# Grouped convolution on quads of tiles, one channel group at a time, with 16 phases on the partitions

**Profiler page.** One profiled execution on the slowest core, in us unless ns is written; L12 is line 12 of the kernel. 1 busy time (PEld: TensorE's weight loads), 2 busy tenths in 40 slices (PEclk: granted clock), 3 DMA queues, 4 the chain that ended last, 5 costly groups with the idle time before them and its releaser, 6 DMA issues.

```text
span 500.2 us, 7960 instructions
## 1 busy us (share of the span) xinstructions
PE 479.3 (96%) x2401; PEld 301.8 (60%) x2433; DVE 406.1 (81%) x837; ACT 242.8 (49%) x431; POOL 14.9 (3%) x52
## 2 busy tenths in 40 slices
PE   5979999999999999999997899999999999999996
PEld 3457777877777877788764344444444444444443
DVE  5774899779987889987768788888888888888885
ACT  2443663746655356532353554444554454444541
POOL 4020000000000000000000000000000000000000
PEclk9789999999999999999999899999999999999999
DMA  8243366234553322332110433434333442334333
GB/s 296 78 166 86 85 192 176 70 80 126 153 158 86 81 61 71 84 78 63 28 42 1 59 80 84 98 89 100 85 76 88 100 100 75 85 89 100 88 74 100
DMA packets 81560, 47.87 MB, mean 96 GB/s; under 512 B 50419, under 2 KB 74227, under 8 KB 81284
## 3 DMA queue, kind: packets, MB, share of 16 engines
q1 hardware_dynamic: 78916, 39.16, 31.5%
q10 hardware_dynamic: 2624, 8.46, 5.2%
HBM read 19.62 MB, written 8.39 MB: 56 GB/s over the span
## 4 chain that ended last, share of the span: by engine, by line
PE 91%; DVE 5%; ACT 1%; DMA 1%; issue 1%; SPq 0%; DVEq 0%; ACTq 0%
PE ps L988 29%; PE ps L904 18%; PE ps L915 14%; PE ps L1003 14%; PE ps L888 5%; PE ps L940 2%; PE ps L925 1%; PE ps L875 1%; PE ps L886 1%; PE ps L862 1%; PE ps L935 1%; PE ps L898 1%; DVE weff L646 1%; DVE region L756 1%; DMA x1p<-x_all 1%
## 5 line engine op out<-in xcount | busy, mean ns | idle before, releaser
L988 PE MATMUL ps<-up_q,zq_all 128*128 128x464 bf16 (+1 forms) x768 | 156.3, 359 | 2.6 <-DVE region L756 2.6
L988 PEld LDWEIGHTS ps<-up_q,zq_all 128*128 (+1 forms) x768 | 75.2, 98 | 79.0 <-issue 4.9
L904 PE MATMUL ps<-weff,yT 128*128 128x512 f32 x384 | 99.1, 406 | 1.5 <-DVE yT L598 1.5
L519 ACT ACTIVATE region<-ps,rowdeq 128x464 f32<-128x464 f32 (+1 forms) x96 | 60.4, 636 | 43.3 <-PE ps L988 43.3
L904 PEld LDWEIGHTS ps<-weff,yT 128*128 128x128 f32 x384 | 72.7, 189 | 14.1
L1003 PE MATMUL ps<-down_q,region 128*128 128x512 bf16 (+1 forms) x336 | 78.0, 379 | 1.5 <-DVE x_all L796 0.7
L915 PE MATMUL ps<-x1s,toep 128*128 128x512 f32 x288 | 76.3, 409 | 1.7 <-DVE x1s L675 1.7
L527 ACT ACTIVATE region<-region,gst 128x1376 f32<-128x1376 f32 x31 | 44.7, 1442 | 66.4 <-DVE gst L771 66.4
L756 DVE SCALAR_TENSOR_TENSOR region<-ps,rowdeq,region 128x464 f32<-128x464 f32 (+1 forms) x96 | 66.3, 691 | 2.2
L759 DVE TENSOR_REDUCE gmax<-region 128x1 f32<-128x464 f32 (+1 forms) x96 | 60.6, 631 | 3.3
L915 PEld LDWEIGHTS ps<-x1s,toep 128*128 128x128 f32 x288 | 51.7, 188 | 13.2 <-DVE x1s L675 2.2
(11 more groups left out here) (131 smaller groups left out, 426.8 us busy)
## 6 DMA issues: line engine op xcount, KB each, us to landing
region<-in_x SPq DMA_DIRECT2D x32, 256.0 KB, 2.8
x1p<-x_all SPq DMA_DIRECT2D x128, 64.0 KB, 2.1
out<-x_all SPq DMA_DIRECT2D x56, 128.0 KB, 1.7
x_all<-in_fw ACTq DMA_DIRECT2D x8, 688.0 KB, 4.5
x_all<-in_fw ACTq DMA_DIRECT2D x5, 512.0 KB, 4.0
x_all<-in_fT SPq DMA_DIRECT2D x1, 1024.0 KB
x_all<-in_wbT SPq DMA_DIRECT2D x1, 1024.0 KB, 7.7
out<-x_all SPq DMA_DIRECT2D x4, 256.0 KB, 2.1
```

Source lines behind the costliest of these rows:

```text
L519: nc.scalar.activation(gate[:, u, c0:c0 + width], ps[:, up_bank(k, u, c), 0:width], ACT.Silu, scale=rowdeq[:, u, 0:1]).then_inc(gate_done, 1)
L904: last = mm(o, yT[yn][:, r, :], weff[wn][:, r, :], start=False, stop=(r == PH - 1 and n == 2))
L988: last = mm(ps[:, bank + half, 0:width], zq_all[:, t, r, :], up_q[half][:, r, c0:c0 + width], start=(r == 0), stop=(r == PH - 1))
```

**Old kernel.**

| | before |
|---|---|
| median time, us | 500.16 |
| profiled execution, its own time / span, us | 501.98 / 500.2 |
| mean granted TensorE clock | 0.986 |
| PE matmul busy, us (share) | 479.3 (96%) |
| DVE busy, us (share) | 406.1 (81%) |
| ACT busy, us (share) | 242.8 (49%) |
| GpSimd busy, us (share) | 14.9 (3%) |
| chain that ended last: PE / DVE / ACT | 91% / 5% / 1% |

**Reference program.**

```python
# x: (128, 32, 512) float32
def reference(x, cond_128, fside_S_0, ...):
    # layer 0: channel mix with per-sample weights, then a 512 -> 512 linear map (base plus low rank)
    x = x + _L0_ffn_ref(_L0_cond_ref(x, cond_128, ...), W_base, b_base, enc0, enc1, coefs0, coefs1, mask0, mask1)
    # layer 1: grouped convolution over the 512 positions, then a gated feed-forward with ternary weights
    x = x + _L1_ffn_ref(_L1_cond_ref(x, cond_128, L1_cond_weight, c_weight, bias), w1, w2, w3)
    return x

def _L1_cond_ref(x, c, weight, c_weight, bias):      # 32 channels, 4 groups, 9 taps, padding 4
    out = lax.conv_general_dilated(x, weight, (1,), [(4, 4)],
                                   dimension_numbers=('NCH', 'OIH', 'NCH'), feature_group_count=4)
    return out + (c @ c_weight.T)[:, :, None] + bias[None, :, None]

def act_quant(x):                                    # one scale per row of 512 (or 1376)
    scale = 127.0 / jnp.clip(jnp.max(jnp.abs(x), axis=-1, keepdims=True), EPS, None)
    return jnp.clip(jnp.round(x * scale), -128.0, 127.0) / scale

def _L1_ffn_ref(x, w1, w2, w3):
    h = jax.nn.silu(bitlinear(x, w1)) * bitlinear(x, w3)   # 512 -> 1376, twice
    return bitlinear(h, w2)                                # 1376 -> 512
```

**Change tried.** The convolution no longer works on single tiles but on one of the four channel groups of a quad of four tiles: 32 such units instead of 32 tiles, each again 128 partitions x 512 columns. The partitions are 16 phases x 8 channels of the group. The rows of a quad go to a DRAM scratch (`spill`) and come back in the new layout (`gather`). One 128 x 128 matrix then covers all products within 16 neighbouring positions; what crosses to the 16 positions on either side comes from a stacked operand (`halo`: high and low parts of the 32 partitions at each edge, moved by four DMAs in `neighbours`). The bias is a first matmul into the same bank. The four PE transposes of the rounded z and their copy by ACT become one DVE block transpose. The high part of y is taken by ACT instead of DVE. The convolution of unit e comes 7 steps after tile e's linear map, and its last units run inside the first 8 steps of stage two. In stage two results go to a buffer `yo` and are stored from there.

```diff
-PH = 4
+PH = 16
...
+QT = 4
+QUADS = TILES // QT
...
+SPLIT, CONV, QUANT = 6, 7, 8
+DRAIN = 8
...
+            def spill(k):
                 for b in range(TB):
+                    sp.dma_start(xd[k, b].rearrange("r c m -> c r m"),
+                                 x1q[b * CH:(b + 1) * CH, k, :, :]).then_inc(spilled, 16)
+            def gather(e):
+                k, gr = divmod(e, GROUPS)
+                sp.wait_ge(spilled, 16 * TB * (k + 1))
...
+                src = xd[k].rearrange("b r (c g) m -> b r c g m", g=GROUPS)[:, :, :, gr, :].rearrange("b r c m -> (r c) b m")
+                sp.dma_start(x1p[e % 2][:].rearrange("p (b t) q -> p b (t q)", b=TB), src).then_inc(shuffled[e % 2], 16)
+            def neighbours(e):
+                sp.wait_ge(xlow_done, e + 1)
...
+                for n0, p0 in ((0, 0), (1, CH)):
+                    sp.dma_start(s[p0:p0 + CH, 0:n - 1], h[n0][0:CH, 1:n]).then_inc(halo_done[e % 2], 16)
+                for n0, p0 in ((1, 2 * CH), (0, 3 * CH)):
+                    sp.dma_start(s[p0:p0 + CH, 1:n], h[n0][P - CH:P, 0:n - 1]).then_inc(halo_done[e % 2], 16)
...
+            def high_y(t):
...
+                nc.scalar.copy(yT[0][:].rearrange("p r c -> p (r c)"), ps[:, t % 2, :]).then_inc(yhigh_done, 1)
...
+            def round_z(e):
...
                 V.tensor_scalar(zqn[:].rearrange("p s q -> p (s q)"), zs[:].rearrange("p s q -> p (s q)"),
                                 MAGIC, MAGIC, ALU.add, ALU.subtract).then_inc(zqn_done, 1)
+                dve.wait_ge(zqn_done, e + 1)
+                dst = zq_all[:, QT * k:QT * (k + 1)].rearrange("p t r (b c g) -> p b t r c g", b=TB, g=GROUPS)[:, :, :, :, :, gr]
+                V.transpose(dst, zqn[:].rearrange("p (b t) (r c) -> p b t r c", b=TB, r=KC)).then_inc(zq_done, 1)
...
+            def dve_step(t):
+                if t:
+                    residual(t - 1)
+                if 0 <= t - SPLIT:
+                    low_x1(t - SPLIT)
+                low_y(t)
+                if 0 <= t - QUANT:
+                    scale_z(t - QUANT)
+                if 0 <= t - CONV:
+                    absmax_z(t - CONV)
...
+                if 0 <= t - CONV:
+                    row_scale(t - CONV)
+                if 0 <= t - QUANT:
+                    round_z(t - QUANT)
...
-            def conv(k, d):
-                t = 4 * k + d
-                pe.wait_ge(xlow_done, t + 1)
-
-                for dq in (-1, 0, 1):
-                    s0 = 2 * PH - 1 - PH * dq
-                    for n, (wn, xn) in enumerate(((0, 0), (0, 1), (1, 0))):
-                        last = mm(ps[:, 4 + d % 2, :], toep[wn][:, s0:s0 + PH, :].rearrange("p r c -> p (r c)"),
-                                  x1s[xn][:, :, 1 + dq:1 + dq + Q], start=(dq == -1 and n == 0), stop=(dq == 1 and n == 2))
-                last.then_inc(z_mm, 1)
+            def conv(e):
...
+                mm(o, pick[:].rearrange("p r c -> p (r c)"), bias, start=True, stop=False)
+                pe.wait_ge(xlow_done, e + 1)
+                for wn, xn in ((0, 0), (0, 1), (1, 0)):
+                    mm(o, toep[wn][:, gr, :], x1s[xn][s][:, :, 1:Q + 1], start=False, stop=False)
+                pe.wait_ge(halo_done[s], 64 * (e // 2 + 1))
+                mm(o, halo_w[0][:, gr, :], halo[s][:, :, 1:Q + 1], start=False, stop=False)
+                mm(o, halo_w[1][:, gr, :], halo[s][:, :, 1:Q + 1], start=False, stop=True).then_inc(z_mm, 1)
...
+            def pe_step(t):
+                e = t - CONV
+                if e >= 0:
+                    conv(e)
+                if t + 1 < TILES:
+                    mix(t + 1)
+                ffn0(t, (0,))
...
+                if e >= 0:
+                    transpose_max(e)
+                ffn0(t, (1, 2, 3))
+                if e >= 0:
+                    spread_scale(e)
...
+            for s in range(DRAIN):
+                t = TILES + s
+                e = t - CONV
+                k, u = s // 2, s % 2
+                if e < TILES:
+                    conv(e)
+                up(k, u, 0)
+                if e < TILES:
+                    transpose_max(e)
...
+                up(k, u, 1)
+                if e < TILES:
+                    spread_scale(e)
+                up(k, u, 2)
+                if s >= 2:
+                    down(k - 1, u)
```

More of the change, by code:

```diff
@@ L39 @@
 GC = CH // GROUPS
-SLOTS = TAPS + 2 * (PH - 1)
+SEG = TB * QT
+PITCH = Q + 2
+SLOTS = 3 * PH
+EDGE = PH - TAPS // 2
 HID = 1376
@@ L102, in build @@
[L102 to L113, removed]
@@ new lines, in build @@
+        toep = [sb(f"toep{n}", [P, GROUPS, P], FP32R) for n in range(2)]
+        halo_w = [sb(f"halo_w{n}", [P, GROUPS, P], FP32R) for n in range(2)]
+        x1s = [[sb(f"x1s{n}{s}", [P, SEG, PITCH], FP32R) for s in range(2)] for n in range(2)]
+        halo = [sb(f"halo{s}", [P, SEG, PITCH], FP32R) for s in range(2)]
+        x1p = [sb(f"x1p{s}", [P, SEG, Q], FP32) for s in range(2)]
+        zs = sb("zs", [P, SEG, Q], FP32)
+        zqn = sb("zqn", [P, SEG, Q], BF16)
+        zmax = sb("zmax", [P, SEG], FP32)
@@ new lines, in build, with sb1 @@
+        mask_t = sb("mask_t", [SEG, QT], FP32)
+        rowdeq = sb("rowdeq", [P, 2, 2], FP32)
+        gmax = sb("gmax", [P, NC], FP32)
+        gst = sb("gst", [P, 2, 4], FP32)
+        with ExitStack() as first:
+            def sb1(name, shape, dt):
+                return first.enter_context(nc.sbuf_tensor(name, shape, dt))
+            weff = [sb1(f"weff{n}", [P, KC, H], FP32R) for n in range(2)]
+            yT = [sb1(f"yT{n}", [P, KC, P], FP32R) for n in range(2)]
+            xs = sb1("xs", [P, NX, KC, P], FP32)
+            rows3 = sb1("rows3", [P, QUADS * P], BF16)
+            sel = sb1("sel", [P, 4, P], BF16)
+            bb3 = sb1("bb3", [P, H], BF16)
+            ones = sb1("ones", [P, P], FP32)
@@ L206, in build @@
         w_free = sem("w_free")
-        x_loaded = [sem(f"x_loaded{s}") for s in range(U1)]
+        x_loaded = [sem(f"x_loaded{s}") for s in range(NX)]
+        spilled = sem("spilled")
         shuffled = [sem(f"shuffled{s}") for s in range(2)]
+        halo_done = [sem(f"halo_done{s}") for s in range(2)]
         yhigh_done = sem("yhigh_done")
@@ L241, in weight_parts, with parts_at @@
             return parts + [(HL, stage2[0:HL, (HK - 1) * H:HK * H], down_q[0:HL, HK - 1, :], H)]
+        def parts_at(table, t):
+            return [(w, i) for w in range(3) if table[w] for i, at in enumerate(table[w]) if at == t]
         def mix_copy(copy, oq, j):
@@ L268, in _ @@
             sp.dma_start(wb_sb, wbT).then_inc(ld_wb, 16)
-            for t in range(1, U1):
+            for t in range(1, NX):
                 sp.dma_start(xs[:, t], x[t]).then_inc(x_loaded[t], 16)
@@ L278, in _ @@
                 sp.dma_start(bb3[k:k + 1, :], part).then_inc(ld_rows, 16)
+            sp.wait_ge(ctx_done, 1)
+            for k in range(3):
+                sp.dma_start(ctx3[GC * k:GC * (k + 1), :], cxs[k]).then_inc(ld_ctx, 16)
+            sp.wait_ge(raw_zeroed, 1)
             for r in range(PH):
[L280 to L283, removed]
@@ L298, in _ @@
[L298 to L308, removed]
+                sp.dma_start(toep_raw[GC * r:GC * (r + 1), :, EDGE + r:EDGE + r + TAPS, :].rearrange("p g s c -> p g (s c)"),
+                             convw.rearrange("i g s c -> i g (s c)")).then_inc(ld_conv, 16)
@@ L310, in turn_g, with store @@
+            def store(t, half):
+                u = t % 2
+                cols = slice(half * H // 2, (half + 1) * H // 2)
+                sp.dma_start(out[t, :, cols], yo[:, u, cols]).then_inc(stored[u], 16)
             def turn_g(u):
                 sp.dma_start_transpose(hT[:, u], gq[:, u, :]).then_inc(hT_done[u], 16)
[L313 to L318, removed]
+            for t in range(TILES):
+                sp_step(t)
@@ new lines, in split_x1, with act_step @@
+            def split_x1(e):
+                s = e % 2
+                act.wait_ge(shuffled[s], 16 * (e // 2 + 1))
+                if e >= 2:
+                    act.wait_ge(z_mm, e - 1)
+                    act.wait_ge(halo_done[s], 64 * (e // 2))
+                nc.scalar.copy(x1s[0][s][:, :, 1:Q + 1], x1p[s][:]).then_inc(xhigh_done, 1)
+            def act_step(t):
+                if 0 <= t - SPLIT < TILES:
+                    split_x1(t - SPLIT)
+                if t < TILES:
+                    high_y(t)
+                for w, i in parts_at(SUM_AT, t):
+                    weight_sum(w, i)
+                for w, i in parts_at(SIGN_AT, t):
+                    weight_sign(w, i)
+                for w, i in parts_at(SIGN_AT, t - 1):
+                    if w < 2:
+                        weight_load(w + 1, i + 1)
@@ L640, in _ @@
             dve.wait_ge(ld_wb, 16)
-            for r in range(PH):
+            for r in range(KC):
                 dve.wait_ge(weff_mm, r + 1)
@@ new lines, in scale_z @@
+            def scale_z(e):
+                dve.wait_ge(srep_mm, e + 1)
```

(142 more changed lines are left out.)

706 lines of the change are left out of this document (320 added, 386 removed).

**Outcome.** Change in run time: +12.0%.

The kernel after takes 561.36 us (median of 4 runs, 559.04 to 566.4), the kernel before in the same comparison 501.45 us. The ratio is 1.120, with a 95% interval of 1.116 to 1.124: 12% slower, far outside the predicted range of 474 to 514 us. The profiled execution took 560.51 us, with a span of 558.3 us, against 501.98 and 500.2 us before.

What follows compares the result with a forecast made beforehand. It took DVE to bound stage one's convolution steps and the mixed steps, TensorE the rest of stage two: start-up 38, seven steps 35, 25 steps 164, eight mixed steps 81, 24 tiles 170, tail 3, in all 491 us, range 474 to 514.

Steps and rivals of the forecast that it cites:

- the start: Start-up of the kernel before the first steps: put at 38 us.
- the seven steps without convolution: First steps of stage one, which carry no convolution yet: 5 us each, 35 us.
- the 25 steps of stage one with convolution: Stage one's remaining steps: 6.5 us each, set by DVE with a round trip to TensorE for the scale, 164 us.
- the rest: Stage two: eight steps with the last convolution units, 81 us; 24 tiles at 7.1 us, 170; tail, 3.
- the mixed steps: Eight stage-two steps also carrying the last convolution units: DVE work 6.0 + 4.1 = 10.1 us each, 81 in all.
- 31 us less in stage one: Stage one's share of the gain; the hand-over also goes, and the eight mixed steps give back about 25 us.
- Halo transfers land late after each spill: Slower-side alternative to a slow block transpose: 0.6 us more per unit, 32 units, near 510 us; slower by over 1%: 0.24.
- The block transpose: DVE's added work per stage-one step: estimated 0.55 us; the slower-side alternative was 1.1 us with its strided destination.
- TensorE's own saving: Stage one, fewer convolution matmuls, transposes and small products: 7.0 us a tile becomes 5.5, alone saving some 50 us.

**Why the prediction was wrong.**

It said 491 us, a gain of 9; the time was 561.4 us, a loss of 60 (12.0%). Against the terms of its sum, the start and the seven steps without convolution took 81 us (73 forecast), the 25 steps of stage one with convolution 203 (164), and the rest 274 (254). The sum left out what the detour through DRAM costs and took the mixed steps as the sum of DVE's work. In its account of the gain, "31 us less in stage one" is not what its sum gives: 225 us less 35 and 164 is 26.

- **The main cause is the detour of x1 through DRAM, which the sum left out.** Every fourth step a quad of tiles, 1 MB, is written to a DRAM scratch (the spill). The sum had 25 steps of 6.5 us, priced by DVE's work alone. They took 8.1 us on average (202.9 us instead of 164), because the step after each 1 MB spill took 11.7 us against 7.0 us for the rest. The edge rows for the next convolution are moved by four transfers which have one step's time to arrive, and beside a spill they arrive late; TensorE waits for them at the head of its step, 23.5 us in all of these 25 steps, and its matmuls then run at a lower granted clock (0.76 to 0.85 in these steps). With the spill left out (and the gather reading the input instead) the kernel took 531.0 us, ratio 1.060 against 1.120: 30 of the 60 us, and the wait was 0.2 us. With the spill only issued by another engine it took 556.4 us, ratio 1.110, and TensorE still waited 16.2 us, so SyncE's line of issues is not what costs most. Whether it is the load on the DMA engines or the gather's wait for the spill's landing was not separated.
- The Trainium skill ("DMA: Bandwidth & Descriptors", section "Issuing engines are not separate DMA queues") says that transfers issued by different engines run on the same 16 DMA engines and interleave, so that another issuer saves only issue time. The trace agrees that they share: with GpSimd issuing the spill, SyncE's four halo issues, 2.4 us elsewhere, lasted 5.7 us beside it (221.8 to 227.5). That took back what SyncE was spared, 3.1 us a spill, and the gain was 5 us for eight spills.
- **"Halo transfers land late after each spill" was named as the rival, at 0.6 us a unit and 510 us.** The mechanism was right and its size was off: six steps lost 4.9 us each (70.3 us with the spill, 41.1 without), 29 us in stage one, and the transposes came on top of it rather than in its stead.
- **The block transpose was taken as 0.55 us and took 1.32 us**, 42.2 us for 32. The Trainium skill ("Vector Engine (DVE) Microarchitecture Reference", section 3.8, "The reshape front-end and per-opcode configuration") says that the transpose is pipelined to one element per cycle per lane. The trace does not bear this out for this instruction with its destination of every fourth element: it took 2.6 ns an element, the rounding of the same 512 elements 0.8 ns (0.41 us). No run here tells whether the stride is the reason. With the transposes left out the kernel took 549.2 us, ratio 1.091: about 15 of the 60 us. In the steps that also make ternary weights the transpose lay on the path (8.4 us fell to 7.2), in the plain ones it did not, and the long steps gave 5.6 us of the gain back to the waits for DMA.
- **The mixed steps were priced as the sum of DVE's work, 10.1 us each.** DVE's work was sized well (38.3 us in 50 us of about four steps), but most of the steps took 11 to 13 us with neither engine full (72.5 of TensorE and 72.7 of DVE in the 92 us from 284 to 376). TensorE's and DVE's programs run in order and wait for each other: TensorE stood 13.4 us in 70 us ahead of the transposed maximum, with an up projection behind it. The hand-over to the result of tile 6 took 102.8 us, against 74.5 before. With that transpose of the maximum put behind the up projection the kernel took 556.2 us, ratio 1.112, and its hand-over 94.2 us; with the block transposes left out it took 94.1 us; with both, and no spill, 86.2 us. So the two explain some 17 of the 28 us, of which 3 may be the spread between runs; of the other 12, about 9 are TensorE's work on the convolution units that stood in stage one before (78.3 us busy there against 69.1), and what is left was not isolated.
- **TensorE's own saving was put at 1.5 us a tile and is 1.1 us**: with the three costs gone it is busy for all of 25 us and a step is 6.0 us, not 5.5. The prediction had DVE set every step at 6.5 us. In two plain steps of the changed kernel (241 to 252 us, 6.2 us each) TensorE is busy for all of 11 us and DVE for 10.0, so there TensorE still sets the pace; only where ternary weights are made did the run without transposes show DVE to set it.
- **The first steps were forecast at 5 us each and took 6 us more than before in all (46.9 us for six against 40.8), though they carry no convolution.** TensorE stood 9.3 us for the load of x for the fourth tile, which came after 16 issues of convolution weights in SyncE's line. With the load put first the kernel took 563.1 us: a wait of 14.0 us stood at a later load. What would free these steps stays open.
- TensorE's granted clock fell where it waited: 0.87 in 300 to 350 us, with 39.7 of 50 us busy (a mean of its two levels, 2.4 and 1.2 GHz), against 1.00 in stage two. That lengthens its matmuls there and adds to the loss. It came with the waits: without the spill, the transposes and the old order it was 1.00 throughout stage one from 75 us on.

The loss is closed by one number: without the spill, the transposes and the old order in the mixed steps the kernel took 501.2 us, ratio 0.999 (0.997 to 1.002). The forecast gain is not there even then: the 25 steps win 19.5 us over the kernel before, and the hand-over (11.7 us), the first steps (4.7) and stage two (1.6) spend nearly all of it.

**What to carry to other kernels.**

A new transfer that feeds the next matmul belongs in the sum with its issue, its landing and everything that shares the DMA engines with it in that step; price the worst step of the cycle (here the one after the spill), not the mean. When two chains of waits run side by side, taking one away shows little (8.0 us in 25 steps with the spill issued by GpSimd, 3.4 us without the transposes) and taking both shows the rest (24.1 us), so a small gain from one edit doesn't clear the other. Steps that mix two stages on in-order engines are not the sum of their work: look for the engine that must be served in the middle of another's step.

**What was not expected of the hardware.**

- A 32 x 32 block transpose on DVE of 128 x 512 bf16 took 1.32 us, 3.2 times the rounding of the same tile (0.41 us).
- Issues wait too: four halo issues on SyncE took 2.4 us alone and 5.7 us while GpSimd's 1 MB spill was under way.
- After a wait of 3.7 us for the halo, TensorE's granted clock fell and eight small matmuls took 1.85 us instead of 1.05 us: the wait was paid for twice.
- The four issues of a spill (256 KB each, in pieces of 512 bytes) took 3.1 us on SyncE and 2.6 us on GpSimd.
